# Graph network, last convolution: two 64-channel tiles share the rows of a TensorE pass

**Profile.** How to read it: one execution, slowest core, us unless ns; L and a number is a source line. 1 busy time by engine, 2 the same in 40 slices (tenths; PEclk the granted TensorE clock), 3 DMA queues, 4 the chain that set the end, 5 groups by cost and what they waited for, 6 DMA issues and landing times. The chain is left out here.

```text
span 11908.3 us, 215188 instructions
## 1 busy us (share of the span) xinstructions
PE 8841.1 (74%) x44805; PEld 6948.9 (58%) x44805; DVE 8535.7 (72%) x21214; ACT 4346.0 (36%) x10856; POOL 8164.1 (69%) x8212
## 2 busy tenths in 40 slices
PE   2899999993665666666666458888888576899995
PEld 1788888882555422222222447777777465666664
DVE  4577777778973455555555348999999896688873
ACT  1455555552002222222222126666666400344431
POOL 4788888883873588888888117777777395578760
PEclk7777877776985677777777659999999797799995
DMA  3444444443850388888888423333333284233331
GB/s 93 102 114 113 114 115 115 115 114 107 221 149 16 69 132 132 132 132 132 132 132 131 151 90 86 92 91 92 90 92 92 58 237 127 76 103 103 103 96 42
DMA packets 1350649, 1320.22 MB, mean 111 GB/s; under 512 B 508622, under 2 KB 1147330, under 8 KB 1349894
## 3 DMA queue, kind: packets, MB, share of 16 engines
q0 software_dynamic: 347904, 594.12, 25.6%
q1 hardware_dynamic: 854716, 616.42, 19.0%
q10 hardware_dynamic: 147914, 108.40, 3.4%
HBM read 800.64 MB, written 517.55 MB: 111 GB/s over the span
## 5 line engine op out<-in xcount | busy, mean ns | idle before, releaser
L737 POOL DMA_INDIRECT e_gd<-tab_dst,e_ix x1568 | 1747.8, 1115 | 477.8 <-issue 477.8
L737 POOL DMA_INDIRECT e_gs<-tab_src,e_ix x1568 | 1634.2, 1042 | 501.3 <-issue 427.6
L788 PE MATMUL e_psS<-e_rows,e_same 128*128 128x480 f32 x1568 | 1124.1, 884 | 863.2 <-DVE e_same L762 863.2
L676 PE MATMUL e_psF<-w_ident,e_F 128*128 128x128 f32 x6272 | 1269.7, 311 | 245.1 <-ACT e_F L1957 230.7
L806 POOL DMA_INDIRECT acc<-e_sums,e_row x784 | 1243.9, 1587 | 238.9 <-issue 218.4
L788 PEld LDWEIGHTS e_psS<-e_rows,e_same 128*128 128x128 f32 x1568 | 435.0, 296 | 1557.4 <-issue 1531.6
L706 ACT ACTIVATE e_FT<-e_psF 128x384 f32<-128x384 f32 (+1 forms) x2352 | 1072.6, 456 | 578.2 <-PE e_psF L676 565.0
L1775 POOL DMA_INDIRECT e_g<-tab_src,e_er x976 | 936.4, 959 | 279.1 <-issue 230.2
L676 PEld LDWEIGHTS e_psF<-w_ident,e_F 128*128 128x128 f32 x6272 | 879.0, 167 | 378.4 <-issue 336.6
L796 ACT ACTIVATE e_sums<-e_psS 128x480 f32<-128x480 f32 x784 | 447.8, 571 | 1529.9 <-PE e_psS L788 1527.8
L737 POOL DMA_INDIRECT e_g<-tab_src,e_ix x784 | 817.3, 1042 | 249.1 <-issue 182.8
(11 more groups left out here) (492 smaller groups left out, 24657.9 us busy)
## 6 DMA issues: line engine op xcount, KB each, us to landing
val<-e_O SPq DMA_DIRECT2D x392, 320.0 KB
s_val<-val ACTq DMA_DIRECT2D x244, 320.0 KB, 3.1
s_val<-val SPq DMA_DIRECT2D x244, 320.0 KB
acc<-w_zeros SPq DMA_DIRECT2D x392, 139.5 KB
n_ag<-acc SPq DMA_DIRECT2D x56, 960.0 KB
e_krow<-in_src_t SPq DMA_DIRECT2D x196, 256.0 KB
sums<-e_total SPq DMA_DIRECT2D x244, 192.0 KB, 2.0
e_es<-in_es SPq DMA_DIRECT2D x196, 130.0 KB
```

The source lines that it names most:

```text
L676: last = nc.tensor.transpose(psF[:, P * g:P * g + P], F[:, k, P * g:P * g + P], ident[:, :])
L737: pool.indirect_dma_start(into[t][u][:, k, :], None, tables[t], bass.IndirectOffsetOnAxis(ix[u][:, t, k:k + 1], 0))\
L788: nc.tensor.matmul(psS[(k) % len(psS)], T["same"][u][:, k, :], values[:, k, :], start=True, stop=True)\
```

**Old kernel.**

| what | value |
|---|---|
| median of 3 runs | 11919.77 us |
| profiled execution: its own time / its span | 11910.06 us / 11908.3 us |
| the stage, 10240 to 11555 us: PE busy, of 1315 us | 1315.00 us, granted clock 0.99 |
| same stretch: VectorE busy | 1080.36 us |
| same stretch: GpSimd busy | 1047.08 us |
| same stretch: ScalarE busy | 546.10 us |
| same stretch: GpSimd idle before a gather, "issue" | 229.1 us, 776 times |
| same stretch: ScalarE waits for a gather's DMA | 513.5 us, 244 times |
| same stretch: VectorE waits for `psS` | 230.4 us, 241 times |
| granted clock in the edge stages of the layers before it | 0.79, 0.76, 0.94 |

**Task.**

```python
h = silu(edge_scalars @ fcW1 * (1.0 / sqrt(RAD)))      # RAD 8 -> HID 64
w = h @ fcW2 * (1.0 / sqrt(HID))                       # 64 -> WNUM 192
wA, wB, wC, wD = w[:, :64], w[:, 64:128], w[:, 128:160], w[:, 160:192]
xs, xv = f_s[edge_src], f_v[edge_src]                  # 64 scalars, 32 vectors
outA = wA * xs * y0
outD = wD * einsum('eud,ed->eu', xv, y1) * INV3
outB = wB[:, :, None] * xs[:, :, None] * y1[:, None, :]
outC = wC[:, :, None] * xv * y0[:, :, None]
agg = segment_sum(concatenate([outA, outD, outB, outC]), edge_dst, n)
```

**Change tried.** The second matrix, `l3_fc2`, becomes a block diagonal of 128 rows and 384 columns: fcW2 twice. `psH` and `h` hold two tiles' channels one below the other on 128 rows, 256 columns for the block. The four matmuls for `psH` (64 output rows, 128 columns) become two (128 output rows, 128 columns), the four for `psW` (64 rows contracted, 192 columns) become two (128 rows contracted, 384 columns, written as two pieces of 192). ScalarE's silu covers 128x256 in place of 64x512.

```diff
-    whole("l3_fc2", [64, 192], D["L3_gnn_fcW2"])
+    blocks("l3_fc2", [P, 2 * 192], D["L3_gnn_fcW2"], [(64 * k, 192 * k) for k in range(2)])
...
-        esT, h = ring("esT", [ER * TM, P], 2), ring("h", [64, ME], 2)
+        esT, h = ring("esT", [ER * TM, P], 2), ring("h", [P, ME // 2], 2)
...
-        psE, psH = S.ps("psE", [ER * TM, 512]), S.ps("psH", [64, 512])
+        psE, psH = S.ps("psE", [ER * TM, 512]), S.ps("psH", [P, 512])
...
-                    for k in range(TM):
-                        last = nc.tensor.matmul(psH[:, P * k:P * k + P], W["l3_fc1"][:, 64 * k:64 * k + 64], esT[u % 2][:, :], start=True, stop=True)
+                    for k in range(TM // 2):
+                        last = nc.tensor.matmul(psH[:, P * k:P * k + P], W["l3_fc1"][:, P * k:P * k + P], esT[u % 2][:, :], start=True, stop=True)
...
-                    for k in range(TM):
-                        last = nc.tensor.matmul(psWs[u % 2][:, k, 0:192], h[u % 2][:, P * k:P * k + P], W["l3_fc2"][:, :], start=True, stop=True)
+                    for k in range(TM // 2):
+                        last = nc.tensor.matmul(psWs[u % 2][:, 2 * k:2 * k + 2, 0:192], h[u % 2][:, P * k:P * k + P],
+                                                W["l3_fc2"][:, :].rearrange("p (t c) -> p t c", t=2), start=True, stop=True)
...
-                    nc.scalar.activation(h[u % 2][:, :], psH[:, :], ACT.Silu, scale=1.0 / float(np.sqrt(8.0))).then_inc(sem("h"), 1)
+                    nc.scalar.activation(h[u % 2][:, :], psH[:, 0:ME // 2], ACT.Silu, scale=1.0 / float(np.sqrt(8.0))).then_inc(sem("h"), 1)
```

**Estimate beforehand.** TensorE's 5.39 us a block was taken as the bound before, GpSimd's after: 5.09 us plus 0.14 us of hold gives 5.23 us, 0.16 us x 244 = 39 us less. Forecast 11885 us, range 11842 to 11925.

**After the run.** About level: a run takes 0.16% more time than it did.

The kernel after took 11948.02 us (median of 40 runs, 11932.43 to 11965.05) against 11928.33 us for the kernel before (40 runs). The ratio is 1.0016, 95% interval 1.0011 to 1.002: slower by 0.16%, where 11885 us had been forecast. The profiled execution took 11955.57 us, span 11953.8 us.

The account below looks back on a forecast made before the run.

Parts of the forecast that it names:

- within 0.2%: Whole kernel: outcome class of a time within 0.2% of the kernel before, chance 0.32.
- slower by over 0.2%: Whole kernel: outcome class of a time more than 0.2% longer than the kernel before, chance 0.12.
- the end of the range: Whole kernel: upper limit of the forecast time, 11925 us.
- TensorE sets the pace now: Last edge stage before the change: TensorE fills the 5.39 us period, with nothing waited for in between.
- The saving on TensorE: Last edge stage: psH saves 0.5 us, psW 0.15 us, together 0.65 us; TensorE then needs about 4.75 us a block.
- the stretch from `psS` to the next turn: Last edge stage, TensorE: psS with the next turn takes 2.88 us; no saving was forecast there.
- GpSimd's own 5.09 us a block: Last edge stage: four gathers and rel take GpSimd 5.09 us with VectorE idle, rel 0.20 us of it.
- The hold after the change: Last edge stage: VectorE holds GpSimd up by between nothing and 0.27 us a block; half, 0.14 us, was taken.
- The sum for the period, 5.23 us: Last edge stage after the change: GpSimd's 5.09 us plus 0.14 us hold; 0.16 us x 244 = 39 us less.
- The way to the other side: Last edge stage: VectorE's hot holds a gather instead of rel; 5.54 us a block, 37 us more, 11957 us.
- A lower clock: Whole kernel: a less filled TensorE might get a lower clock; called a smaller risk, no size given.

**Why the prediction was wrong.**

**The outcome.** The kernel became slower by 0.16% because GpSimd, not TensorE, sets the pace of the last edge stage after the change, and VectorE's operations with two SBUF inputs hold GpSimd up by 0.47 us in a block. With those operations reading one input from PSUM, the changed kernel took 11835.26 us, ratio 0.9934 to the kernel before; with the same edit the kernel before stayed where it was, ratio 1.0003. So the change by itself is worth 0.27 us a block, 65 us or 0.5%, and the hold takes that and a little more.

The forecast was 35 us less than the kernel before; measured were 20 us more. The 0.16% lies in the class "within 0.2%", which had a chance of 0.32, not in "slower by over 0.2%" with 0.12; on the chip of the experiments it was 0.33%. Of the 23 us by which the time passed the end of the range, 9 are the kernel before's own, whose median of 40 runs is 11928.33 us where the forecast started from 11919.77.

The sum closes in these four traces, two of them of the changed kernel with its `psH` matmuls issued twice. A block without holds takes 5.10 us (measured with them removed; gather 0.953 us, `rel` 0.209 us); four gathers and one `rel` over that give:

| kernel | gather, rel (mean us) | held, us a block | 5.10 + held | measured |
|---|---|---|---|---|
| before | 0.959, 0.479 | 0.29 | 5.39 | 5.39 |
| after | 1.040, 0.326 | 0.47 | 5.57 | 5.57 |
| after, `psH` twice, 11876.99 us | 0.993, 0.207 | 0.16 | 5.26 | 5.26 |
| after, `psH` twice, 11961.63 us | 1.045, 0.368 | 0.53 | 5.63 | 5.63 |

**Point by point.**

- "TensorE sets the pace now", by 5.39 us a block with nothing waited for: right. Taking the holds off GpSimd in the kernel before changed nothing.
- The saving on TensorE, 0.65 us, leaving about 4.75 us: nearly right in the sum, partly by luck. With the two `psH` matmuls of the changed kernel issued twice over, TensorE was never idle at 5.26 us a block (the execution of 11876.99 us); one pass of `psH` less, 1.09 - 0.61 = 0.48 us, gives 4.79 us, a saving of 0.61 us. `psH` gave 0.40 us of it in place of 0.5 and `psW` 0.10 in place of 0.15; another 0.10 us came off the stretch from `psS` to the next turn (2.68 to 2.58 us), which the sum held unchanged, and why is open.
- GpSimd's own 5.09 us a block stands behind TensorE: right, 5.10 us measured.
- The hold after the change "lies between nothing and 0.27 us", with half of it, 0.14 us, in the sum: wrong, and this is the step that failed. It measured 0.47 us. The bound was taken from the one meeting that the kernel before shows, `rel` (the index tensor) under `hot` (the 0/1 matrix). But that hold is small because TensorE paced VectorE: GpSimd, with 0.3 us to spare in each block, drifted forward until `rel` ran into `hot` (`rel` took 0.21 us in the stage's first four blocks, 0.38 in the fifth, 0.47 to 0.48 from then on) and was kept just that long, while its gathers' starts fell next to operations that don't hold it. As soon as the gathers' landing starts VectorE, several meetings fall in one block: the gathers run into the pair of products of `bs` (weights times gathered scalars) and the directions (218 of 884 gathers, 1.18 us each, 0.23 us a block) and into `prod`, the product of the gathered vectors and the directions (127 gathers, 1.16 us each, 0.13 us a block), and `rel` still meets `hot` in 95 of 220 blocks (0.12 us a block). That the lost slack brings these meetings about is argued from the traces; no run sets where they fall. The sum for the period, 5.23 us, missed 5.57 us by this term alone: 0.34 x 244 = 83 us in the trace.
- The way to the other side, 5.54 us a block with a gather held in place of `rel`: right in kind and nearly in size (5.57), wrong in the operation. It named `hot`, which met 1 of the 884 gathers; it was the products of `bs` and the directions, and `prod`. The trace of before shows such a meeting, at its very start: a gather of 1.44 us under `hot` at 10259.27.
- A lower clock: didn't occur, the granted clock stayed at 1.00 in the stage.

**What stays open.** The traces put the stage 42.5 us longer, the medians of 40 runs the whole kernel 19.7 us, and those on the chip of the experiments 34.7 us (11951.54 against 11916.82). The rest of the kernel varies by up to 21 us between the traces (10593 to 10614 us). Whether all executions of the changed kernel run at 5.57 us a block can't be told from two traces, and what decides between the two kinds of execution of one program was not tried. That the operand which is fought over is the second SBUF read is argued from the edit that cured it; the shares of the three operations are read from the first trace of the changed kernel, and none was run by itself.

**What to carry to other kernels.**

Before shortening the engine that sets the pace, take the time of the next engine from its worst meetings with its neighbours, not from its free run or from the meeting seen today: a fixed phase between two engines is held in place by the slack that the change removes. Here 0.3 us of slack hid 0.27 us of hold, and without the slack the hold was 0.47 us. Where GpSimd gathers beside VectorE, look first for VectorE operations with both inputs in SBUF; with one of the inputs in PSUM, at the same length, gathers under them took 0.95 to 0.97 us.

**What the runs showed of the hardware.**

- VectorE's `tensor_tensor` with both inputs in SBUF holds up an indirect gather issued by GpSimd until it ends, if it began more than about 0.04 us before the gather and has more than about 0.13 us left then: 1.18 us on average for the products of 128x384 elements (up to 1.33 us), up to 1.44 us for the comparison of 128x512, against 0.95 us. If it began later, the gather took 0.95 us and the operation up to 0.63 us in place of 0.56. With one input in PSUM the gathers took 0.95 to 0.97 us. The Trainium skill, on the page "SBUF — State Buffer", section "Who interferes with whom", infers the opposite for descriptor generation.
- A 128x4 integer addition on GpSimd takes 0.21 us alone and 0.48 us beside the 128x512 comparison with both inputs in SBUF; beside the same comparison with one input in PSUM it took 0.21 us.
- One program can run the same stage at 5.26 or 5.63 us a block in different executions, at the same granted clock of 1.00; two of eleven executions took 11877 and 11880 us, nine 11960 to 11981 us.
- A matmul of 384 columns written as two pieces of 192 costs no more than its halves: 0.70 us each for two (1.39 us with 128 rows contracted) against 1.50 us for four of 192 columns with 64 rows.
